# Reordering the setup of a fused mixture-of-experts and attention kernel: the small loads' queue, the first all-reduce, and the order of the weight splits

### What does this kernel compute?

```python
def ffn(x):                                   # x: 4096 x 256
    probs = softmax(x @ gate_weight.T)        # 32 experts
    combine = top-8 weights, cut at a cumulative 0.8, renormalised
    for w_gu, w_d, ce in experts:             # w_gu 192 x 256, w_d 256 x 96
        g, u = split(x @ w_gu.T)
        out = out + (silu(g) * u) @ w_d.T * ce[:, None]
x = x + 0.5 * ffn(layernorm(x))
x = x + attention(layernorm(x))               # 16 heads of 16, 4 KV heads, rope
x = x + 0.5 * ffn(layernorm(x))
```

### What does the change do?

Four things move. The five small loads go from SyncE's queue to ScalarE's. GpSimd's first all-reduce stands first in its program, ahead of the power op of the layer norm, and the low half of token group 0 (`rows_low(0)`) goes from VectorE to GpSimd. VectorE takes the small weights' maxima before it touches x, and forms the low halves of the small weights and the routing's first step before the large reductions. ScalarE scales the small weights ahead of copying the transposed rows, and writes the down weight's high half after one piece of the gate and up weight instead of after two.

```diff
--- before.py
+++ after.py
@@ -347,8 +347,6 @@
         def _(sp):
             x_rows = x.rearrange("(i p) h -> p i h", p=P)
             sp.dma_start(X[:, 0:2 * GT, :], x_rows[:, 0:2 * GT, :]).then_inc(x_in, 16)
-            for v, src in ((st_g, wg), (st_q, wq), (st_k, wk), (st_v, wv), (st_o, wo)):
-                sp.dma_start(v, src).then_inc(small_in, 16)
             for k in range(KT):
                 n = n_gu // KT
                 sp.dma_start(st_gu[:, k * n:(k + 1) * n], wgu[:, k * n:(k + 1) * n]).then_inc(gu_in[k], 16)
@@ -485,6 +483,9 @@
         def _(pool):
             pool.memset(mhalf[:, :], -0.5).then_inc(consts_set, 1)
             pool.wait_ge(consts_set, 1)
+            pool.wait_ge(amax_small, 1)
+            pool.partition_all_reduce(wmax[:, S_G:N_SCALES], amax[:, S_G:N_SCALES], P, ABSMAX).then_inc(wmax_small, 1)
+
             def inverse_roots(i):
 
                 pool.wait_ge(var_ready, i + 1)
@@ -528,8 +529,7 @@
                 pool.tensor_tensor(osp[1], otok_f, osp[0], ALU.subtract).then_inc(o_lo, 1)
 
             inverse_roots(0)
-            pool.wait_ge(amax_small, 1)
-            pool.partition_all_reduce(wmax[:, S_G:N_SCALES], amax[:, S_G:N_SCALES], P, ABSMAX).then_inc(wmax_small, 1)
+            rows_low(0)
             pool.wait_ge(amax_gu, 1)
             pool.partition_all_reduce(wmax[:, S_GU:S_GU + 1], amax[:, S_GU:S_GU + 1], P, ABSMAX).then_inc(wmax_gu, 1)
             pool.wait_ge(amax_d, 1)
@@ -561,6 +561,8 @@
         @block.scalar
         def _(act):
             act.dma_start(ident[:, :], ident_c).then_inc(const_in, 16)
+            for v, src in ((st_g, wg), (st_q, wq), (st_k, wk), (st_v, wv), (st_o, wo)):
+                act.dma_start(v, src).then_inc(small_in, 16)
 
             def rows_high(i):
 
@@ -634,19 +636,19 @@
                     take_tokens(n, j, bank)
 
             rows_high(0)
-            take_rows(0, 0, 0, B_O)
-            take_rows(0, 0, 1, B_O)
             act.wait_ge(scales_small, 1)
             for i, v, w in ((S_Q, st_q, WQ), (S_K, st_k, WK), (S_V, st_v, WV)):
                 act.activation(flat(w[0]), v, ACT.Identity, scale=up[:, i:i + 1])
             act.activation(flat(WO[0]), st_o, ACT.Identity, scale=up[:, S_O:S_O + 1]).then_inc(small_hi, 1)
+            take_rows(0, 0, 0, B_O)
+            take_rows(0, 0, 1, B_O)
             exponentials(0)
             act.wait_ge(scales_gu, 1)
             for q in range(PIECES):
                 for k in range(KT):
                     ins = act.activation(hi_pieces[:, q, k], in_pieces[:, q, k], ACT.Identity, scale=up[:, S_GU:S_GU + 1])
                 ins.then_inc(gu_hi, 1)
-                if q == 1:
+                if q == 0:
                     act.wait_ge(scales_d, 1)
                     act.activation(flat(WD[0]), st_d, ACT.Identity, scale=up[:, S_D:S_D + 1]).then_inc(d_hi, 1)
             for d in range(-1, SLOTS + 2):
@@ -917,37 +919,34 @@
                 if name == "out_y":
                     add_outputs(n, j, bank)
 
-            dve.wait_ge(x_in, 16)
-            norm(0, 0, 0)
-            norm(0, 0, 1)
             dve.wait_ge(small_in, 16 * len(small))
             for i, v in small[:-1]:
                 link(amax_of(i, v))
             amax_of(*small[-1]).then_inc(amax_small, 1)
-            norm(0, 0, 2)
-            norm(0, 0, 3)
+            dve.wait_ge(x_in, 16)
+            norm(0, 0, 0)
+            norm(0, 0, 1)
             dve.wait_ge(wmax_small, 1)
             link(power_of_two(S_G, N_SCALES))
             dve.tensor_scalar(flat(WG[0]), st_g, up[:, S_G:S_G + 1], None, mul).then_inc(scales_small, 1)
             dve.wait_ge(scales_small, 1)
-            dve.wait_ge(xn_ready, 1)
-            dve.wait_ge(xs_hi, 1)
-            dve.tensor_tensor(flat(XS[1]), flat(XN), flat(XS[0]), ALU.subtract).then_inc(xs_lo, 1)
             low_weights(S_G, st_g, flat(WG[0]), flat(WG[1])).then_inc(g_split, 1)
             link(dve.tensor_scalar(F_LOGIT, wmax[:, S_G:S_G + 1], 1 / XW, None, mul))
+            norm(0, 0, 2)
+            norm(0, 0, 3)
             link(dve.scalar_tensor_tensor(F_EXP, wmax[:, S_Q:S_Q + 1], HD ** -0.5 / 64, wmax[:, S_K:S_K + 1],
                                           mul, mul))
             link(dve.scalar_tensor_tensor(F_O, wmax[:, S_V:S_V + 1], 2.0 ** -18, wmax[:, S_O:S_O + 1], mul, mul))
+            split_small()
+            route(0, 0, B_O)
             dve.wait_ge(gu_in[0], 16)
             link(dve.tensor_reduce(amax[:, S_GU:S_GU + 1], st_gu[:, 0:n_gu // KT], AX_X, ALU.max,
                                    apply_absolute_value=True))
             dve.wait_ge(gu_in[1], 16)
-            route(0, 0, B_O)
             link(dve.tensor_reduce(pad[:, :], st_gu[:, n_gu // KT:], AX_X, ALU.max, apply_absolute_value=True))
             dve.tensor_tensor(amax[:, S_GU:S_GU + 1], amax[:, S_GU:S_GU + 1], pad[:, :], ALU.max).then_inc(amax_gu, 1)
             for piece in range(1, 4):
                 route(0, piece)
-            split_small()
             dve.wait_ge(wmax_gu, 1)
             link(power_of_two(S_GU, S_GU + 1))
             link(dve.tensor_scalar(F_TANH, wmax[:, S_GU:S_GU + 1], 0.5 / XW, None, mul))
```

### Where does the old version spend its time?

How to read it: one execution, slowest core, us unless ns; L and a number is a source line. 1 busy time by engine, 2 the same in 40 slices (tenths; PEclk the granted TensorE clock), 3 DMA queues, 4 the chain that set the end, 5 groups by cost and what they waited for, 6 DMA issues and landing times.

```text
span 2364.0 us, 48461 instructions
## 1 busy us (share of the span) xinstructions
PE 2279.1 (96%) x19616; PEld 1517.4 (64%) x19616; DVE 1570.8 (66%) x3107; ACT 1236.7 (52%) x1966; POOL 1050.9 (44%) x863
## 2 busy tenths in 40 slices
PE   0899999999999999999999999999999999999999
PEld 0788875555555556556555555555655665688887
DVE  7656558877777777777777776776776763354543
ACT  3333332466665666666566566656666656633332
POOL 0666663443443443344334343433433434366665
PEclk9999999999999999999999999999999999999999
DMA  5210111011011011001101001010010000011010
GB/s 203 77 36 29 36 48 49 10 26 41 17 31 42 15 34 30 27 22 41 29 19 51 20 22 36 23 33 19 22 30 22 13 30 19 15 33 29 19 38 19
DMA packets 96343, 80.24 MB, mean 34 GB/s; under 512 B 40308, under 2 KB 88692, under 8 KB 95736
## 3 DMA queue, kind: packets, MB, share of 16 engines
q1 hardware_dynamic: 95976, 77.11, 11.4%
q10 hardware_dynamic: 144, 0.03, 0.0%
HBM read 64.25 MB, written 12.85 MB: 33 GB/s over the span
## 4 chain that ended last, share of the span: by engine, by line
PE 92%; DVE 6%; issue 1%; SPq 0%; ACT 0%; DMA 0%; POOL 0%; POOLq 0%; DVEq 0%; ACTq 0%
PE PS L1070 42%; PE PS L1088 21%; PE PS L1100 11%; PE PS L1131 11%; PE PS L1042 2%; DVE arena L857 1%; PE PS L1112 1%; PE PS L1017 1%; PE PS L1045 1%; PE PS L1172 1%; PE PS L1158 1%; DVE arena L834 0%; DVE amax L698 0%; PE PS L1026 0%; DVE WGU L709 0%
## 5 line engine op out<-in xcount | busy, mean ns | idle before, releaser
L1070 PE MATMUL PS<-XT,WGU 128*128 128x256 f16 x9216 | 1117.1, 274 | 48.9 <-DVE WGU L709 32.0
L1070 PEld LDWEIGHTS PS<-XT,WGU 128*128 128x128 f16 x9216 | 875.0, 98 | 279.8 <-issue 131.9
L519 POOL TENSOR_TENSOR arena<-arena 128x512 f16<-128x512 f32 x384 | 447.3, 1165 | 1197.4 <-ACT arena L594 1197.4
L857 DVE TENSOR_REDUCE arena<-PS 128x1 f32<-128x512 f32 x1024 | 657.7, 684 | 369.6 <-PE PS L1100 367.6
L617 ACT ACTIVATE arena<-PS,fac 128x512 f32<-128x512 f32 x1024 | 647.4, 685 | 236.2 <-PE PS L1112 234.9
L587 ACT ACTIVATE arena<-PS,fac 128x512 f32<-128x512 f32 x384 | 264.0, 688 | 760.6 <-PE PS L1070 760.6
L1088 PE MATMUL PS<-WD,arena 128*128 128x256 f16 x4608 | 568.0, 273 | 1.8 <-POOL arena L519 1.6
L1088 PEld LDWEIGHTS PS<-WD,arena 128*128 128x128 f16 x4608 | 432.3, 98 | 141.5 <-issue 89.9
L514 POOL TENSOR_TENSOR arena<-arena 128x512 f32<-128x512 f32 x384 | 492.9, 1284 | 47.0 <-DVE arena L842 45.6
L834 DVE SCALAR_TENSOR_TENSOR arena<-arena,PS 128x512 f32<-128x512 f32 x384 | 261.0, 680 | 281.2 <-ACT arena L587 280.7
L1100 PE MATMUL PS<-arena 48*128 48x512 f16 x1024 | 311.9, 382 | 7.4 <-DMA arena<-k_scratch 4.6
(11 more groups left out here) (115 smaller groups left out, 835.0 us busy)
## 6 DMA issues: line engine op xcount, KB each, us to landing
arena<-ce_scratch SPq DMA_DIRECT2D x256, 128.0 KB, 3.3
arena<-wgu SPq DMA_DIRECT2D x2, 3072.0 KB, 16.1
arena<-q_scratch SPq DMA_DIRECT2D x96, 64.0 KB, 2.2
arena<-ktab_c SPq DMA_DIRECT2D x16, 256.0 KB, 4.1
q_scratch<-arena SPq DMA_DIRECT2D x32, 128.0 KB, 1.7
out<-X SPq DMA_DIRECT2D x8, 512.0 KB, 3.0
X<-wd SPq DMA_DIRECT2D x1, 3072.0 KB, 26.3
X<-x SPq DMA_DIRECT2D x1, 3072.0 KB, 15.4
```

Of the source, the lines that this page charges most:

```text
L519: pool.tensor_tensor(hs[1][:, d % HS, :], tw[d % 2], hs[0][:, d % HS, :], ALU.subtract).then_inc(lo_done, 1)
L857: dve.tensor_reduce(mx[:, half * REP * QT + c:half * REP * QT + c + 1], PS[:, B_MAX + half, :], AX_X, ALU.max).then_inc(max_taken, 1)
L1070: ins = pe.matmul(PS[:, b, j * HALF_G:(j + 1) * HALF_G], WGU[w][:, kt, part * CHUNKS + c + j, :], XT[r][:, k % 2, kt, half * HALF_G:(half ...
```

### What were the times without the change?

| | before |
|---|---|
| median of 3 runs | 2365.77 us (2365.58 to 2366.19) |
| the profiled execution | 2365.77 us, span 2364.0 us |
| PE busy | 2279.1 us (96%) |
| DVE busy | 1570.8 us (66%) |
| ACT busy | 1236.7 us (52%) |
| POOL busy | 1050.9 us (44%) |

### Faster or slower?

Run time went up by 1.3%.

| | before | after |
|---|---|---|
| median | 2365.98 us (4 runs) | 2397.63 us (4 runs, 2396.12 to 2398.11) |
| profiled execution, span | 2365.77, 2364.0 us | 2396.93, 2395.1 us |
| PE busy | 2279.1 us (96%) | 2280.0 us (95%) |
| DVE, ACT, POOL busy | 1570.8, 1236.7, 1050.9 us | 1568.7, 1235.5, 1052.1 us |

The kernel became slower by 31.6 us: the ratio is 1.0133, 95% interval 1.0115 to 1.015. No engine has more to do, so the time is idle time, and it lies in the setup. The first windows of the kernel after show DVE, ACT and POOL with nothing at all to run for more than 20 us, while the DMA engines are full. Columns: busy time of each engine, granted clock, DMA share, GB/s.

What follows compares the result with a forecast made beforehand. TensorE is busy nearly without a gap from about 83 us, so the setup's handover decides: scales 0.6 to 1 us later plus 2.8 us at the end, together +3.6 us, gives 2369.4 us, range 2367.0 to 2372.3.

Steps and rivals of the forecast that it cites:

- The direction: Whole kernel: 3.6 us slower; chances faster 0.06, same 0.70, slower 0.24.
- the 2.8 us at the end of the setup: ScalarE's wait for the down scale: one big-weight piece ahead, not two, moves the first gate 2.9 us; 2.8 us stay.
- if the small loads land at about 9 us, as before: Start of setup: condition under which the scales come 0.6 to 1 us later.
- 2 us should they lose to the big loads instead: Small loads in the setup: if they lose to the big loads, the end is 2 us later than forecast.
- a preparation that starts when the queue reaches it: GpSimd's first all-reduce: preparation now starts at about 0.8 us, over by 9 to 10, freeing some 4 us on VectorE.
- two large reductions: VectorE's matrix reductions in the setup, 6.55 us each: start near 25.6 us instead of 21.9.
- their maximum 13.9 us behind that start: Maximum of the matrix reductions in the setup: comes at about 39.5 us, against 35.6.
- 0.6 to 1 us for the order of the work: Start of setup: later reductions, with small splits already done giving back 3 of 3.9 us; scales 0.6 to 1 us later.

### Why the kernel became 31.6 us slower, and where the prediction failed

The prediction was 2369.4 us, 3.6 us slower, from 2367.0 to 2372.3. It measured 2397.63 us, against 2365.98. The direction was right; the size was wrong by a factor of nine, because one condition that the sum hung on did not hold, and one cost was missing in two places. Of what it counted, the 2.8 us at the end of the setup came as it said; nearly all the rest is from what it had left out, so that the direction says little for the sum.

**The main cause: the small weights landed at 31.0 us instead of 9.4.** They were moved from SyncE's queue, where they stood ahead of 9 MB of gate, up and down weights, to ScalarE's queue, where they run beside them. With nothing but these five loads put back, the changed kernel took 2380.27 us, 17.4 us less; with nothing but these five loads moved, the old kernel took 2384.06 us against 2366.43, 17.6 us more. At VectorE's first gated product, where the main loop takes over from the setup, the two differences are 17.7 and 17.5 us. So the queue explains 17 to 18 of the 31.6 us, under either order of work. The prediction added up its time "if the small loads land at about 9 us, as before", and allowed 2 us should they lose to the big loads instead. That is the step that failed: they did lose, and the landing came 21.6 us late. Neither the 9 us nor the 2 us was worked out from how two queues share the DMA engines.

**How the queues share.** A small load has 128 rows of 256 B to 4 KB, 8 for each of 16 DMA engines; each big load has 128 rows of 24 KB. The loads of the Q, K and V weights landed one after another at 15.4, 23.0 and 30.5 us, 7.5 us apart. Eight rows of 24 KB on 16 engines are 3.1 MB, which at the 427 GB/s of that window take 7.4 us. With the big loads cut so that a row is 4 KB, the loads of Q, K, V and O landed at 9.9, 11.5, 13.0 and 14.9 us, and the kernel took 2384.77 us, 12.9 us less than the changed one. The packets show it directly: in the changed kernel each queue moved 17 rows from 18 to 19 us, 0.42 MB on SyncE's and 0.02 MB on ScalarE's; with the big loads cut, each moved 57 packets from 7 to 8 us, 0.20 and 0.23 MB. So the queues took turns by count, row for row, and not by bytes, and the queue with short rows got the smaller share. The Trainium skill, page "DMA: Bandwidth & Descriptors", section "Queues, rings and completion order", says that each DMA engine goes round robin between the queues that have work for it and drains a whole packet of descriptors from one before it switches. The traces agree that the turn is counted and not weighed, with 17 packets against 17, and 57 against 57.

**The cost that was missing: GpSimd changes over in both directions.** The prediction read the 6 us delay of the first all-reduce as a preparation that starts when the queue reaches it, and put the all-reduce first to see it hidden. That held: it began 0.2 us after its input. In the old order with the late small loads, where the power op still stands ahead, it also began 0.1 us after its input (34.21 against 34.08), 24.3 us after the power op. But the power op (the inverse root of the layer norm's variance) that now follows started 6.98 us after the all-reduce ended, and VectorE waited 5.44 us for it. The prediction's sum has no term for this. With that op replaced by a plain subtraction on VectorE, which leaves out the inverse root of the first layer norm, the kernel took 2392.43 us (one run), 5.2 us less, and the same 6.99 us idle appeared ahead of GpSimd's next elementwise operation, a subtraction. The change over thus belongs to the pair of kinds of operation, and a swap of the two does not take it off the path: it moves from before the all-reduce, where VectorE had waited 4.4 us, to behind it. The kernel before also had the change back to elementwise work, but in a stretch of 16.96 us in which GpSimd was idle anyway. The Trainium skill, page "GPSIMD Engine Reference", section "2.1 Instruction dispatch", gives about 6 us for the first call to a freshly loaded kernel of GpSimd, with no instruction that a profile shows. The traces have an idle time of that kind, 6.98 us with the DMA engines idle, and 10.5 to 11.3 us, more than that figure, while loads ran. That it is such a load of code, no run here shows.

**Why 21.6 us of landing were worth 17.4.** After the late landing all loads were over, and the change over was shorter. With the small loads on SyncE's queue the maxima started at 9.56 us, but the power op came 10.82 us after the all-reduce, and VectorE waited 9.28 us for it instead of 5.44. That leaves 17.7 us; the two profiled spans are 16.8 us apart, as 0.9 us were lost at a later stall of TensorE (told last), and the medians 17.4. In the old order the late landing hid the 6 us delay of the all-reduce, of which VectorE had waited 4.4 us, so that 21.7 us became 17.3.

**The end of the setup was read rightly.** The prediction gave 2.8 us to ScalarE making one piece of the big weight instead of two before it waits for the down scale. From the down scale to the first gated product the lag grew from 27.7 to 30.5 us, which is 2.8. With the two pieces put back ahead of the down weight's high half the kernel took 2394.29 us, 3.3 us less.

**The order on VectorE.** Its two large reductions were forecast to begin at 25.6 us and began at 53.03. Of the 27.4 us, 21.7 are the landing and 5.4 the wait for the power op, which leaves 0.3. The prediction then put their maximum 13.9 us behind that start; two reductions of 6.55 us took 13.2 (66.19), so its sum was 0.7 us too long there. With the small loads back on SyncE's queue, that subtraction in place of the power op and the two pieces put back, all at once, the kernel took 2370.75 us (one run), against 2366.17 for the kernel before, where the prediction had 0.6 to 1 us for the order of the work. The trace puts the 4.6 us left down to the low half of the first rows, now on GpSimd: its input was ready at 19.1 us and it started at 24.26, after the all-reduce's change over, and VectorE then waited 5.18 us for what follows. Here too the prediction had counted no wait for GpSimd. No run put that low half alone back on VectorE.

The account by runs: 17.4 us for the queue, 9.5 for the power op and the pieces together (2380.27 to 2370.75), 4.6 for what is left; the sum is 31.5. At the first gated product, before that stall, the same three steps are 17.7, 7.8 and 5.0 us, in all the 30.5 us measured there; some 1.5 of the 9.5 us thus come from the stall. What a kernel with the new order and no change over on the path would take was not tried.

### What carries over to other kernels?

Put a load that the start of a kernel waits for ahead of the big loads in the same queue: on a queue of its own, beside rows of 24 KB, the last of these small loads landed 27.5 us after its issue instead of 6.0. Cutting the big loads into rows of 4 KB gave back 12.9 us, less than the 17.4 us of the old place in the queue; to hold the big loads back was not tried. Before moving a load, compare the bytes of a row on either queue. And where GpSimd shows idle time by "issue" ahead of an all-reduce, look at both neighbours: count every change between an all-reduce and an elementwise operation, and put each where GpSimd would be idle anyway.

### What did the runs show of the hardware that was not expected?

GpSimd's change over from the all-reduce to an elementwise operation took longer while loads ran: 6.98 and 6.99 us with no DMA traffic, 10.82, 10.51 and 11.33 us with loads at 408 to 427 GB/s. The other direction, in the kernel before, took 8.42 us at 435 GB/s. In no run was the traffic the only thing that differed, so that it is the cause is likely and not shown.

A stall of TensorE of about the same length costs different amounts. In every kernel TensorE waits 4.6 to 4.8 us for the first K rows of the attention, between 350 and 385 us. In windows just behind it (granted clock third from the end), the kernel before had

```profile
352.60:355.00 2.40, 2.36 (x11) 1.45 (x12) 1.88 (x3) 0.00 (x0) 0.00 (x0) 0.63 0.35 100
355.00:358.00 3.00, 3.00 (x19) 1.52 (x16) 1.89 (x3) 0.00 (x0) 1.25 (x1) 0.73 0.38 111
```

and the changed kernel with the small loads back on SyncE's queue had

```profile
365.40:367.80 2.40, 2.40 (x9) 1.14 (x10) 1.79 (x3) 0.00 (x0) 0.00 (x0) 0.50 0.41 102
367.80:370.80 3.00, 3.00 (x12) 1.32 (x11) 1.72 (x4) 0.00 (x0) 0.87 (x1) 0.50 0.43 115
370.80:374.80 4.00, 4.00 (x32) 2.72 (x31) 1.54 (x3) 1.04 (x2) 0.40 (x1) 0.87 0.34 86
```

A granted clock of 0.50 is the 1.2 GHz level, 1.00 the 2.4 GHz one. The second kernel stayed longer at the lower level: it was 12.75 us behind the first when the stall ended (365.39 against 352.64) and 14.1 us behind six microseconds later (372.82 against 358.69, the same transposes). So a shift of the setup can change the end by 1.4 us more than itself. The changed kernel lay between: 30.5 us behind the kernel before at the end of the stall (383.10) and 30.9 at the same transposes (389.63). These are single traces; why the clock stayed low longer, they do not show.
